# A shorter TensorE warm-up and two filter casts moved ahead in chunk 0 of a DLRM interaction kernel

## What was changed

The number of warm-up products goes from 29 to 22. In chunk 0 ScalarE casts filter group 3 behind bank 0 instead of bank 1, and group 4 behind bank 1 instead of bank 4; inside bank 0's turn the cast comes ahead of `round_c0(1)`. GpSimd makes both low parts one after the other behind its second gather for chunk 2; before, it made one behind the second and one behind the third gather. The edit of the loads on the SyncE queue only names the bound (`F1_NEXT`), and loads the same groups in the same order.

```diff
-WARM = 29
+WARM = 22
 KEEP_WARM = 3
-F1_EARLY = 4
+F1_EARLY, F1_NEXT = 4, 5
 F1_POOL = (3, 4)
-F1_AT = {3: 1, 4: 4, 5: 12, 6: 14, 7: 19}
+F1_AT = {3: 0, 4: 1, 5: 12, 6: 14, 7: 19}
...
                 if c == 1:
-                    load_f1(F1_EARLY)
+                    for n in range(F1_EARLY, F1_NEXT):
+                        load_f1(n)
...
-                    for n in range(F1_EARLY + 1, GROUPS1):
+                    for n in range(F1_NEXT, GROUPS1):
                         load_f1(n)
...
             for j in range(GATHERS):
                 gather(2, j)
-                if j > 0 and j <= len(F1_POOL):
-                    low_f1(F1_POOL[j - 1])
+                if j == 1:
+                    for n in F1_POOL:
+                        low_f1(n)
```

## The computation

```python
e = stack([tbl_f[ids[:, f]] for f in range(32)], axis=1)     # 1024 x 32 fields x 32 dims
def cin(x0, filters):                                        # compressed interaction network
    prev, outs = x0, []
    for W in filters:                                        # (1, 32*32, 128), (1, 32*128, 128)
        z = einsum('bhd,bmd->bhmd', x0, prev).reshape(b, h * m, d)
        prev = relu(einsum('bpd,pn->bnd', z, W[0]))
        outs.append(prev)
    return sum(concatenate(outs, axis=1), axis=-1)
z = cin(e, (filter_0, filter_1))
h = concatenate([z, dense_ctx], axis=1)
h = maximum(h @ W_top1 + b_top1, 0); h = maximum(h @ W_top2 + b_top2, 0)
y = h @ W_top3
```

## The kernel as it stood

| what | value |
|---|---|
| median of 3 runs | 241.0 us (240.75 to 241.56) |
| profiled execution: its own time | 241.23 us |
| its span, slowest core (core 1) | 239.2 us |
| spans of cores 0 to 3 | 238.6, 239.2, 236.9, 238.5 us |
| spans of cores 4 to 7 | 235.7, 235.2, 235.5, 235.3 us |
| busy on core 1 | TensorE 97%, VectorE 89%, ScalarE 84%, GpSimd 64% |
| warm-up products on core 1 | 29, starts from 1.47 us; the first real product starts at 11.08 us |
| first quarter of the embedding cast (input of the first real product) | ScalarE, from 9.44 us |
| TensorE busy, core 1, 30 to 35, 35 to 40, 45 to 60 us | 4.92 of 5, 4.36 of 5, 15.00 of 15 |

### Its profile

The page is one execution under the profiler, slowest core; times in us unless marked ns, Lnnn a source line. Parts: engine busy times, 40 slices in busy tenths (PEclk is TensorE's granted clock), DMA queues, the critical chain, the costliest instruction groups (busy, mean ns, idle before and its releaser), DMA issues.

```text
span 239.2 us, 3891 instructions; the slowest of 8 cores (235.2 to 239.2 us)
## 1 busy us (share of the span) xinstructions
PE 231.7 (97%) x1031; PEld 184.1 (77%) x1031; DVE 212.8 (89%) x590; ACT 201.1 (84%) x685; POOL 154.2 (64%) x117
## 2 busy tenths in 40 slices
PE   7959998999999999999999999999999999999996
PEld 5857775878877877788878887788778887888785
DVE  2549899989999999989998999989998999779981
ACT  3348999699979997999889997999799988988851
POOL 4714779371699557892798369863748165987950
PEclk9999999999999999999999999999999999999999
DMA  5456957958929399549936695939981355780000
GB/s 113 100 112 160 262 124 138 281 136 197 242 34 183 78 217 194 114 95 226 219 75 129 112 266 112 178 72 203 214 162 37 68 89 108 181 207 0 3 0 0
DMA packets 19727, 32.53 MB, mean 136 GB/s; under 512 B 3001, under 2 KB 9658, under 8 KB 19706
## 3 DMA queue, kind: packets, MB, share of 16 engines
q0 software_dynamic: 7856, 15.21, 36.5%
q1 hardware_dynamic: 11706, 16.50, 24.8%
q10 hardware_dynamic: 144, 0.59, 0.9%
HBM read 16.69 MB, written 0.92 MB: 74 GB/s over the span
## 4 chain that ended last, share of the span: by engine, by line
PE 85%; DVE 7%; DMA 2%; another core or an unknown queue 2%; issue 2%; ACT 1%; DVEq 0%; ACTq 0%
PE ring L918 24%; PE ring L920 23%; PE ring L919 23%; PE acc L890 3%; PE acc L896 3%; PE acc L891 2%; DVE acc_dve L703 2%; DMA w_raw<-in_w 2%; DVE prod L646 2%; DVE lo L652 1%; PE ring L1031 1%; DVE f1l L786 1%; DMA rows_sb<-in_rows 1%; PE acc L900 1%
## 5 line engine op out<-in xcount | busy, mean ns | idle before, releaser
L703 DVE SCALAR_TENSOR_TENSOR acc_dve<-ring,ecol,acc_dve 128x128 f32<-128x128 f32 x392 | 107.2, 340 | 4.9 <-ACT acc_pool L540 3.3
L918 PE MATMUL ring<-f1l,c0h 128*128 128x512 f32 x256 | 102.5, 400 | 0.8 <-DVE c0l L678 0.7
L920 PE MATMUL ring<-f1h,c0l 128*128 128x512 f32 x256 | 100.9, 394 | 0.0
L919 PE MATMUL ring<-f1h,c0h 128*128 128x512 f32 x256 | 100.8, 394 | 0.0
L540 ACT ACTIVATE scaled_t<-ring,ecol 128x128 f32<-128x128 f32 x318 | 92.5, 419 | 9.8 <-PE ring L920 7.7
L918 PEld LDWEIGHTS ring<-f1l,c0h 128*128 128x128 f32 x256 | 48.2, 188 | 15.5 <-DVE c0l L678 1.6
L920 PEld LDWEIGHTS ring<-f1h,c0l 128*128 128x128 f32 x256 | 48.1, 188 | 11.2
L919 PEld LDWEIGHTS ring<-f1h,c0h 128*128 128x128 f32 x256 | 48.2, 188 | 10.4
L388 POOL DMA_DIRECT2D acc_pool<-scaled_t x30 | 31.3, 1054 | 26.7 <-ACT scaled_t L540 25.7
L356 POOL DMA_INDIRECT emb<-in_table,table_row x32 | 35.9, 1123 | 7.8 <-issue 7.4
L540 ACT ACTIVATE acc_pool<-ring,ecol 128x128 f32<-128x128 f32 x112 | 37.0, 410 | 0.0
(11 more groups left out here) (119 smaller groups left out, 235.5 us busy)
## 6 DMA issues: line engine op xcount, KB each, us to landing
acc_pool<-scaled_t POOLq DMA_DIRECT2D x18, 512.0 KB, 5.8
eshift<-scratch SPq DMA_DIRECT2D x28, 256.0 KB
acc_pool<-scaled_t POOLq DMA_DIRECT2D x12, 256.0 KB, 7.1
e<-scratch SPq DMA_DIRECT2D x42, 64.0 KB
w_raw<-in_w SPq DMA_DIRECT2D x8, 256.0 KB, 4.1
e<-scratch SPq DMA_DIRECT2D x7, 256.0 KB
acc_pool<-w_raw POOLq DMA_DIRECT2D x3, 512.0 KB
scratch<-emb SPq DMA_DIRECT2D x14, 64.0 KB
```

Source lines behind the costliest of these rows:

```text
L703: nc.vector.scalar_tensor_tensor(out=acc, in0=t, scalar=e, in1=acc, op0=ALU.mult, op1=ALU.add).then_inc(mac_done, 1)
L918: pe.matmul(o, ch, f1l[:, h:h + HPB], start=True, stop=False)
L919: pe.matmul(o, ch, f1h[:, h:h + HPB], start=False, stop=False)
L920: pe.matmul(o, cl, f1h[:, h:h + HPB], start=False, stop=True).then_inc(filled, 1)
```

## Forecast, written ahead of the run

TensorE, 97% busy, sets the time; only its gaps before 45 us count. From 241.0 us, the casts take 1.2 and the warm-up 0, giving 239.8 us, range 238.6 to 241.1.

## On the chip

The kernel now needs 0.76% less time.

The changed kernel takes 239.03 us (median of 18 runs) against 240.97 us before (18 runs). The ratio is 0.9924 with a 95% interval of 0.9909 to 0.9939, so about 1.8 us faster. One run of the changed kernel took 256.3 us, with two cores at a granted clock (the share of full speed that TensorE is given) of 0.864; runs with such a drop on one die stay out of all ratios and mean spans. The profiled execution took 239.54 us by its own time, with a span of 237.5 us on its slowest core, again core 1.

The account below looks back on a forecast made before the run.

Parts of the forecast that it names:

- the warm-up's term: Start of the kernel: seven fewer products end warm-up about 1.6 us sooner, up to 1 us usable, yet counted as 0.
- only gaps of TensorE ahead of 45 us were to be had: TensorE, 97% busy, has no idle time from 45 us on, so only removing earlier gaps moves the end.
- The wait for `lo`: TensorE's 0.6 us wait for VectorE's low parts, between 33 and 41 us, expected mostly to go.
- The other listed wait: TensorE's 0.4 us wait for VectorE's low parts, between 33 and 41 us, expected mostly to go.
- Slow starts: Around TensorE's waits for low parts: some 0.5 us, ring waits included, expected mostly to go.
- VectorE and GpSimd exclude each other when both read SBUF: At VectorE's first chunk 2 product: 1.95 us, longer by GpSimd's 1.30 us low part; moving those parts puts VectorE 1.3 us earlier.
- the size of the casts: Earlier casts mostly remove TensorE's waits for VectorE's low parts and nearby slow starts: 1.2 us in the likeliest case.
- ScalarE running about 0.6 us ahead: One cast falls into ScalarE's wait for the first layer, so ScalarE runs about 0.6 us earlier.
- the head start is lost in: Core 1's ScalarE stood still 4.43 us until 14.84 us; this stall swallows the shorter warm-up's gain, counted 0.
- The way to slower: More idle time before TensorE's clock drops all slow cores to half speed after the stall, losing 1.5 to 2 us: about 241.8 us.

## Looking back

### Why the prediction was right in its number and wrong in the warm-up's term

**Right: only gaps of TensorE ahead of 45 us were to be had.** The prediction said that TensorE is busy without a break from 45 us on, so that only what closes its gaps before that moves the end, and it expected about 1.2 us from the gaps behind VectorE's low parts. On the slowest core TensorE went from bank 16 to bank 20 of chunk 0 in 3.47 instead of 4.71 us, which is 1.24 us, and it is still without a gap from 45 to 60 us. The parts of that sum came out otherwise than counted. The wait for `lo`, listed as 0.6 us, gave 0.8 us with the slow start behind it. The other listed wait, 0.4 us for VectorE's low part of a filter group, is one of the weight loads and did not go: it is 0.4 us after the change too. Slow starts at 34 to 35 us gave 0.3 us.

**Right, but said too widely: VectorE and GpSimd exclude each other when both read SBUF**, the core's on-chip memory. The prediction read this from one product of 1.95 us whose excess was the length of GpSimd's low part (1.30 us). In the changed kernel that product takes 0.68 us. With GpSimd's two low parts put back onto the products, and ScalarE's early casts and the short warm-up kept, it took 2.12 us and the kernel 240.38 us, which gives back 1.2 of the 1.8 us. With one low part moved from GpSimd to VectorE in the kernel before, VectorE reached the next products in 6.16 instead of 6.83 us although it had one instruction more to do. It is the product of two SBUF tensors that waits. VectorE's multiply-adds take one input from PSUM (the memory that TensorE writes its results to) and add it to sums in SBUF; they kept their 2.15 us for eight beside the low parts. And only VectorE waited: GpSimd's low parts took 1.28 to 1.32 us in every profile, beside a product or not. The Trainium skill, in SBUF — State Buffer, section "SBUF: two separate sides", states such a lock for a VectorE instruction with two SBUF inputs against a GpSimd one that reads SBUF, held for the whole instruction. The traces agree in which pairs block and which do not: 1.95 us for the product of two SBUF tensors, 2.15 us as usual for the multiply-adds. The Trainium skill, in the same section, gives the lock to whichever of the two starts first; the recorded starts show VectorE first by 0.09 us (28.82 against 28.91 us), and yet it was VectorE that waited. On each core of the kernel before, its product ended 0.55 to 0.57 us behind GpSimd's second low part, whichever of the two had the earlier start.

**Right: the size of the casts, 1.2 us.** With the casts alone moved the kernel took 239.78 us, a ratio of 0.9951 (0.9927 to 0.9974), which is 1.2 us.

**Partly right: ScalarE running about 0.6 us ahead.** On core 1 ScalarE kept chunk 0's first-layer result at 29.37 instead of 29.91 us, of which 0.12 us is the earlier start of chunk 0, so its lead was 0.4 us. The cast did fall into the wait, but the lead was not what shortened the time. With the low parts put back, core 0 kept the lead and still took 4.97 us from bank 16 to bank 20; with a low part moved to VectorE in the kernel before there was no lead, and it took 4.01 us on core 1 instead of 4.71.

**Wrong: the warm-up counted as 0.** The step that failed was that "the head start is lost in" the stall of the slower die, a stretch between about 11 and 15 us in which several engines stand still. With 22 warm-up products alone the kernel took 239.99 us, a ratio of 0.995 (0.9927 to 0.9973), 1.2 us faster. With the 29 products narrowed to end earlier it took 240.22 us, 0.6 us faster. On core 3 the 29 products ran past the arrival of the embeddings, and TensorE took up the first real product 1.27 us behind the start of its cast instead of 0.41. ScalarE's first step then missed the time ahead of the stall (14.12 us against 11.05), and the first bank started at 19.81 against 18.68 us. Here the steps that had been done ahead of the stall no longer stood behind it. The prediction had the row of the late step (14.84 us on core 1) and took it as a fixed date. That path is shown on core 3 alone; on core 0 the step was on time with 29 products (11.18 us), and what held its first bank until 20.09 us is not shown.

**The main cause of the outcome** is thus two changes that add up: the low parts off VectorE's product (0.68 instead of 1.95 us), and a warm-up that ends before its successor is ready. Each is worth about 1.2 us by its own run; together they gave 1.8 us, within what the intervals allow for a sum. By mean spans of the two slowest cores the parts are 1.4 and 1.2 us for the casts and 0.8 and 1.0 us for the warm-up, and the changed kernel stands 2.0 and 1.8 us below before (236.8 and 236.7 against 238.8 and 238.5 us; these four were not measured together). The prediction's 239.8 us was high by 0.8 us, less than the warm-up's term by itself. That the time still lay within the stated range is in part luck: by its own run the term left out was as large as the one counted, and the two together gave less than their sum.

**The way to slower** that the prediction named, half speed behind a longer idle time, did show, though not on enough cores to turn the result. On core 1 of the changed kernel TensorE was granted 0.50 from 16 to 18 us. Its first product behind the stall stood 1.07 us earlier than the same product in the kernel before (15.75 against 16.82 us); by 18.2 us nothing of that was left, and its first bank started only 0.13 us earlier. With the short warm-up alone, a core without the stall started its first bank 1.0 us later (17.68 against 16.65 us), hidden by the slower cores of the other die. The Trainium skill, in TensorE: Matmul & The Clock Gate, section "What's actually happening", has the two levels of 1.2 and 2.4 GHz; the granted clock of 0.50 is the lower one.

**Open:** what the stall between about 11 and 15 us is. Holding back half of the early filter loads changed nothing (ratio 1.0), so these two loads are not its cause.

### What to carry to other kernels

Before placing work on GpSimd, look at what VectorE does in the same microsecond: here a low part beside multiply-adds from PSUM cost nothing, beside a product of two SBUF tensors it cost its full length, and even VectorE doing it itself was cheaper. A warm-up should end when the first real input arrives, and not much before, as the idle time went with a lower clock later on. It is worth checking on each core, since two took up their input over 1 us behind the start of its cast, where five others did so within 0.41 us. When several engines stand still until a common date, count which of their steps come ahead of it: work that slips just past the start of such a stall can be dear.

### What the runs showed of the hardware beyond what was expected

- The stall goes with a die: on one chip it lay on cores 0 to 3 (mean spans of the kernel before up to 238.8 us against 235.8), on another on cores 4 to 7 (up to 238.5 against 235.5 us). Whether it can change its die on one chip is not shown.
- A VectorE product that meets two GpSimd low parts back to back waits for both: 2.12 to 2.21 us instead of 0.68 on the four cores where it started 0.3 to 0.4 us ahead of the end of the first one.
- Idle time ahead of the embedding products goes with a lower clock some microseconds later, on cores that have no stall at all: on cores 4 to 7 the mean granted clock was 0.993 or lower in only 2 of 112 cases with the full warm-up (28 runs of the kernel before), with 22 products alone in 24 of 48 (12 runs). On the other chip, where cores 0 to 3 had no stall, it was 0 of 80 with the full warm-up and 15 of 48 with the narrower products.
